# Cross-attention on eight cores: output projection in plain fp32, residual sums in pieces, values turned earlier

## The chip, the cores and the metric

The kernel runs on the 8 cores of one Trainium2 chip. Every core works on its own 256 of the 2048 query rows and on nothing of the others; no data passes between cores. The time is the device time of one execution in microseconds (us), set by the slowest core. The profile shows one execution on its slowest core, here core 4.

## The reference

One layer of grouped cross-attention with a residual and a layer norm, all in fp32 (B 4, 512 queries, 64 keys, width 512, 32 query heads and 8 key heads of 16):

```python
q = x @ Wq + bq;  k = ctx @ Wk + bk;  v = ctx @ Wv + bv
scores = einsum('bkgld,bksd->bkgls', q, k) / 4 + mask
attn = softmax(scores, axis=-1)
out = einsum('bkgls,bksd->bkgld', attn, v)     # heads put side by side
h = out @ Wo + bo + x
y = (h - mean(h)) * rsqrt(var(h) + 1e-6) * gamma + beta
```

## The kernel before, in words

The instructions of each engine are written out by hand in one list per engine; semaphores order the engines among each other. So each engine runs its list strictly in the order in which the source calls the helper functions, and moving a call moves everything behind it.

The 32 query heads are worked in NC = 4 groups c = 0..3, each of 8 heads, one per key head. The 256 rows are T, two tiles t of 128. Steps of one group, with the helper that issues them:

- `queries(c)` on TensorE (line 244): four fp32 products of 256 columns into one PSUM bank. Each fp32 product stands in the trace as two matmul records. `copy_queries(c)` on ScalarE (line 391) copies the result out with the bias.
- `scores(c)` on TensorE (line 268) adds query times key to the mask, which ScalarE has put into the bank with `place_mask` (line 409).
- `peaks(c)` and `max_parts(c)` on VectorE: a maximum per query (line 478), then three small operations on 128x16 elements (lines 494, 496, 498) that split the maximum into three bf16 parts, then a transpose (line 500). All of the small ones read two tensors of SBUF.
- `shift(c)` on TensorE (line 280) subtracts the maximum in PSUM; `exps(c)` on ScalarE (line 396) takes the exponentials.
- `outputs(c)` on TensorE (line 300) multiplies with the values; a column of ones beside them gives the sum. `invert_sums(c)` and `divide(c)` on VectorE (lines 512, 517) normalise.
- `turn_outputs(c)` on TensorE (line 315) transposes the result, so that it can be the stationary operand of the output projection.
- The output projection before: `o_high` on ScalarE (line 419, for the last group `last_o_high`, 424) copies the turned output rounded to fp32r, `o_low` on VectorE (line 522, `last_o_low`, 527) writes the remainder. The weight Wo is split the same way, `wo_high` on ScalarE (line 428) and `wo_low` on GpSimd (line 617). `project(c, t)` (lines 323 to 325) then does three fp32r products of 512 columns: high times high, high times low, low times high.

The residual: GpSimd adds bo to x (`res`, line 634, one instruction of 512 columns for each tile t), ScalarE puts the sum into the projection's bank with `place(t)` (line 415), and the projection adds onto it. The list of ScalarE holds `place(0)` behind `copy_queries(3)` and `place(1)` ahead of `exps(2)`.

The values: `values()` on TensorE (line 226), a copy that repeats and biases them on ScalarE (`vt_rep`, line 445, behind `copy_queries(1)` in its list), `turn_values()` on TensorE (line 233), and the block of values on VectorE (line 541). `warm_up` issues products with zeros (line 330) that compute nothing; two of them (FILL_X) stand between `turn_values` and `shift(0)`.

The end: `measure`, `centre` and `finish` on VectorE (lines 585 to 599) with two small GpSimd operations (640, 642) do the layer norm of a tile, and the sync engine stores it. The list of TensorE around the change:

```python
            queries(1, range(3, NK))
            turn_values()
            warm_up(ps_y[:, 1, :], FILL_X)
            shift(0)
            scores(1)
            queries(2)
            outputs(0)
            scores(2)
            shift(1)
            queries(3)
            outputs(1)
            turn_outputs(0)
            scores(3)
            shift(2)
```

Of the kernel before, what the change touches and what calls it, by code (L numbers as in the profile page):

```python
# [7 lines left out]
ALU = mybir.AluOpType  # L8
ACT = mybir.ActivationFunctionType
AX = mybir.AxisListType  # L10
F32 = mybir.dt.float32
F32R = mybir.dt.float32r
# [23 lines left out]
WARM_UP = 4  # L36
FILL_X = 2


# [15 lines left out]
def cross_attention(nc, head, first_a, first_b, wq, wv, wo, x_n, vec, out):  # L55
    with ExitStack() as ctx:
        def sb(name, shape, dt=F32):
            return ctx.enter_context(nc.sbuf_tensor(name, shape, dt))
# [4 lines left out]
        def sem(name):  # L63
            return ctx.enter_context(nc.semaphore(name))
# [12 lines left out]
        wo_raw = sb("wo_raw", [P, NC, D])  # L77
        wo_hi = sb("wo_hi", [P, NC, D], F32R)
        wo_lo = sb("wo_lo", [P, NC, D], F32R)
        res = sb("res", [P, NT, D])  # L80
# [13 lines left out]
        o_norm = sb("o_norm", [P, NC, NT, P])  # L94
        o_hi = sb("o_hi", [P, NC, T], F32R)
        o_lo = sb("o_lo", [P, NC, T], F32R)
        stats = sb("stats", [P, NT, 6])
# [39 lines left out]
        v_ready = sem("v_ready")  # L137
        wo_hi_ready = sem("wo_hi_ready")
        wo_lo_ready = sem("wo_lo_ready")
        q_done = sem("q_done")  # L140
# [12 lines left out]
        o_t_done = sem("o_t_done")  # L153
        o_hi_done = sem("o_hi_done")
        o_lo_done = sem("o_lo_done")
        y_opened = sem("y_opened")
# [18 lines left out]
        def turned_place(c, t):  # L175
            if c == NC - 1:
                return ps_s[:, 1, t, 0:P]
            return ps_w[:, t * P:(t + 1) * P]
# [32 lines left out]
        def _(pe):  # L211
# [94 lines left out]
            def turn_outputs(c, tiles=range(NT)):  # L306
                if c == 0:
                    pe.wait_ge(q_ready, NC)
                elif c < NC - 1:
                    pe.wait_ge(o_lo_done, NT * c)  # L310
                elif c == NC - 1:
                    pe.wait_ge(exp_done, QPC * NC)
                for t in tiles:
                    pe.wait_ge(o_norm_done, NT * c + t + 1)
                    nc.tensor.transpose(turned_place(c, t), o_norm[:, c, t, :], identity).then_inc(o_t_done, 1)

            def project(c, t):
                pe.wait_ge(wo_lo_ready, c + 1)
                if c == 0:
                    pe.wait_ge(placed, t + 1)  # L320
                pe.wait_ge(o_lo_done, NT * c + (t + 1 if c == NC - 1 else NT))
                oh, ol = (o[:, c, t * P:(t + 1) * P] for o in (o_hi, o_lo))
                mm(ps_y[:, t, :], oh, wo_hi[:, c, :], start=False, stop=False, skip_group_check=True)  # L323
                mm(ps_y[:, t, :], oh, wo_lo[:, c, :], start=False, stop=False, skip_group_check=True)  # L324
                last = mm(ps_y[:, t, :], ol, wo_hi[:, c, :], start=False, stop=c == NC - 1, skip_group_check=True)  # L325
                if c == NC - 1:
                    last.then_inc(y_done, 1)
# [5 lines left out]
            def warm_up(bank, n):  # L333
                for _ in range(n):
                    zero_bank(bank)
# [21 lines left out]
            turn_values()  # L357
            warm_up(ps_y[:, 1, :], FILL_X)
            shift(0)
# [26 lines left out]
        def _(act):  # L386
# [24 lines left out]
            def place(t):  # L411

                act.wait_ge(q_ready, t + 2)
                act.wait_ge(res_ready, t + 1)
                go(ps_y[:, t, :], res[:, t, :], ACT.Copy).then_inc(placed, 1)

            def o_high(c):
                act.wait_ge(o_t_done, NT * (c + 1))
                go(o_hi[:, c, :], ps_w[:, 0:T], ACT.Copy).then_inc(o_hi_done, NT)

            def last_o_high(t):
                c = NC - 1
                act.wait_ge(o_t_done, NT * c + t + 1)
                go(o_hi[:, c, t * P:(t + 1) * P], turned_place(c, t), ACT.Copy).then_inc(o_hi_done, 1)

            def wo_high(c):
                act.wait_ge(wo_in[c * 2 // NC], 16)
                go(wo_hi[:, c, :], wo_raw[:, c, :], ACT.Copy).then_inc(wo_hi_ready, 1)  # L428

# [4 lines left out]
            for q in range(QPC):  # L434
# [7 lines left out]
            copy_queries(0)  # L442
            copy_queries(1)
            act.wait_ge(vt_done, 1)
            go(vt_rep[:].rearrange("p h (g s) -> p h g s", g=KPQ),
               ps_o[:, 0:S].rearrange("p (h o s) -> p h o s", h=2, o=1).broadcast_to([P, 2, KPQ, HALF]),
               ACT.Identity, bias=early_sb[:, E_BV:E_BV + 1]).then_inc(vt_repeated, 1)
            exps(0)
            for q in range(QPC):
                place_mask(2, q)  # L450
            wo_high(0)
            copy_queries(2)
            wo_high(1)
            wo_high(2)
            exps(1)
# [4 lines left out]
            place(0)  # L460
            o_high(0)
            place(1)
            exps(2)
            o_high(1)
            wo_high(3)
            exps(3)
            o_high(2)
            for t in range(NT):
                last_o_high(t)

        @block.vector
        def _(dve):
            v = nc.vector

            def peaks(c):
# [5 lines left out]
            def max_parts(c):  # L481


                def column(part):
                    at = part * QPC
                    return max_cols[:, :, at:at + QPC].rearrange("p n q -> p q n")

                def upper(part):
                    at = part * QPC
                    words = max_cols[:].bitcast(BF16).rearrange("p n (e w) -> p n e w", w=2)  # L490
                    return words[:, :, at:at + QPC, 1].rearrange("p n q -> p q n")

                dve.wait_ge(half_max_done, QPC * (c + 1))
                v.tensor_tensor(column(0), half_max[:, :, 0, :], half_max[:, :, 1, :], ALU.max).then_inc(max_top_done, 1)
                dve.wait_ge(max_top_done, c + 1)
                v.tensor_tensor(column(1), column(0), upper(0), ALU.subtract).then_inc(max_mid_done, 1)  # L496
                dve.wait_ge(max_mid_done, c + 1)
                v.tensor_tensor(column(2), column(1), upper(1), ALU.subtract).then_inc(max_low_done, 1)  # L498
                dve.wait_ge(max_low_done, c + 1)
                v.transpose(max_rows[:, c, :], max_cols[:].rearrange("p n e -> p (n e)")).then_inc(max_ready, 1)  # L500
# [13 lines left out]
            def divide(c, tiles=slice(0, NT)):  # L514
# [3 lines left out]
                                sums.broadcast_to([P, n, HD]), ALU.mult).then_inc(o_norm_done, tiles.stop - tiles.start)  # L518

            def o_low(c):  # L520
                dve.wait_ge(o_hi_done, NT * (c + 1))
                v.tensor_tensor(o_lo[:, c, :], ps_w[:, 0:T], o_hi[:, c, :].bitcast(F32), ALU.subtract).then_inc(o_lo_done, NT)  # L522

            def last_o_low(t):
                c, cols = NC - 1, slice(t * P, (t + 1) * P)
                dve.wait_ge(o_hi_done, NT * c + t + 1)
                v.tensor_tensor(o_lo[:, c, cols], turned_place(c, t), o_hi[:, c, cols].bitcast(F32), ALU.subtract).then_inc(o_lo_done, 1)

# [40 lines left out]
            divide(1)  # L569
            o_low(0)  # L570
            peaks(3)
            max_parts(3)
            o_low(1)
            invert_sums(2)
            divide(2)
            o_low(2)
            invert_sums(3, slice(0, 1))
            divide(3, slice(0, 1))
            last_o_low(0)
            invert_sums(3, slice(1, 2))  # L580
# [22 lines left out]
            measure(0)  # L603
            last_o_low(1)
            centre(0)
# [6 lines left out]
        def _(pool):  # L612
            gp = nc.gpsimd

            def wo_low(c):
                pool.wait_ge(wo_hi_ready, c + 1)
                gp.tensor_tensor(wo_lo[:, c, :], wo_raw[:, c, :], wo_hi[:, c, :].bitcast(F32), ALU.subtract).then_inc(wo_lo_ready, 1)  # L617

# [10 lines left out]

            wo_low(0)  # L630
            pool.wait_ge(res_in, 16)
            pool.wait_ge(vec_in, 16)
            for t in range(NT):
                gp.tensor_tensor(res[:, t, :], res[:, t, :], vec_sb[:, 0, :], ALU.add).then_inc(res_ready, 1)  # L634
            for c in range(1, NC):
                wo_low(c)

            for t in range(NT):
                pool.wait_ge(mean_done, t + 1)
                gp.tensor_tensor(var_eps[:, t:t + 1], mean_var[:, t, 1:2], eps[:], ALU.add).then_inc(eps_done, 1)  # L640
                pool.wait_ge(eps_done, t + 1)
                gp.tensor_tensor(rstd[:, t:t + 1], var_eps[:, t:t + 1], neg_half[:], ALU.pow).then_inc(rstd_done, 1)
# [60 lines left out]
```

## Time and profile before

| | us |
|---|---|
| median of the two timed runs | 46.9 (46.4 and 47.4) |
| the profiled execution, its own time | 46.27 |
| span of its slowest core (core 4), first to last instruction | 44.5 |
| spans of the eight cores | 43.2 to 44.5 |
| busy on core 4: TensorE, VectorE, ScalarE, GpSimd | 35.2, 24.8, 17.2, 10.3 |

The span is what the trace shows; the 1.8 us between it and the execution's own time lie outside the recorded instructions. Sums are made within the span and then set against 46.27 us. A busy time of an engine is a mean over stages with different limits, so it doesn't tell alone what bounds a stage.

### The profile page before, as it was taken

The page shows a single profiled execution, that of the slowest core. Times are in us where ns is not written, and L with a number is a line of the kernel's source. Part 1 is how long each engine was busy: PE and PEld are TensorE (multiplying, and loading weights), DVE is VectorE, ACT ScalarE, POOL GpSimd, SP SyncE. Part 2 cuts the span into 40 slices and gives each one's busy share as a digit, 9 for nine tenths or more (in the row PEclk, how much of TensorE's full clock was granted, in tenths as well). Part 3 has the DMA queues.
Part 4 walks back from the last instruction along what each step waited for, and adds up shares of the span by engine and source line. Part 5 has one row for each costly group of instructions (what it writes and reads, how often), then busy time and mean ns, then how long its engine had stood idle before and what let it go on. Part 6 is the DMA issues. An engine that isn't in the chain of part 4 may idle for free.

```text
span 44.5 us, 741 instructions; the slowest of 8 cores (43.2 to 44.5 us)
## 1 busy us (share of the span) xinstructions
PE 35.2 (79%) x273; PEld 23.7 (53%) x273; DVE 24.8 (56%) x53; ACT 17.2 (39%) x35; POOL 10.3 (23%) x20
## 2 busy tenths in 40 slices
PE   1999999998999299999999996981977899930000
PEld 1333499765695236869586762661655677800000
DVE  0000425230198030999999999999525449888700
ACT  3900410774000729949199676910750211000000
POOL 5000320000000000074999930083000001406000
PEclk9999999999999999999999999999999999999998
DMA  0178999899999999740000000000000000006051
GB/s 0 41 207 249 289 193 276 243 321 334 385 359 219 243 206 197 293 201 26 0 0 0 0 0 0 0 0 0 0 15 0 0 0 7 0 0 236 0 180 56
DMA packets 2019, 5.31 MB, mean 119 GB/s; under 512 B 224, under 2 KB 480, under 8 KB 2016
## 3 DMA queue, kind: packets, MB, share of 16 engines
q1 hardware_dynamic: 2016, 5.27, 41.4%
q8 instruction: 2, 0.03, 0.3%
q14 instruction: 1, 0.01, 0.1%
HBM read 4.74 MB, written 0.52 MB: 118 GB/s over the span
## 4 chain that ended last, share of the span: by engine, by line
PE 50%; DVE 31%; issue 6%; ACT 3%; POOLq 1%; DVEq 1%; POOL 1%; ACTq 0%
DVE half_max L478 9%; DVE max_cols L496 6%; DVE max_cols L498 6%; PE ps_s L268 5%; PE ps_y L323 5%; PE ps_y L244 5%; PE ps_y L330 4%; PE ps_s L330 4%; PE ps_w L244 4%; PE ps_o L330 4%; PE ps_y L325 4%; PE ps_y L324 4%; PE ps_o L218 4%; PE ps_s L280 2%; PE ps_s L253 2%
## 5 line engine op out<-in xcount | busy, mean ns | idle before, releaser
L617 POOL TENSOR_TENSOR wo_lo<-wo_raw,wo_hi 128x512 fp32r<-128x512 f32 x4 | 5.0, 1268 | 16.4 <-ACT wo_hi L428 16.4
L478 DVE TRANSPOSE_TENSOR_REDUCE half_max<-ps_s 128x16 f32<-128x512 f32 x8 | 5.2, 694 | 4.3 <-PE ps_s L268 4.3
L396 ACT ACTIVATE probs<-ps_s 128x512 f32<-128x512 f32 x8 | 4.3, 594 | 5.0 <-PE ps_s L280 5.0
L268 PE MATMUL ps_s<-q_sb,k_blk 64*128 64x256 f32 x32 | 4.5, 401 | 0.1
L323 PE MATMUL ps_y<-wo_hi,o_hi 128*128 128x512 f32 x8 | 3.6, 444 | 0.7 <-DVE o_lo L522 0.5
L547 DVE TENSOR_TENSOR mask_pick<-early_sb 128x512 f32<-128x512 f32 x1 | 0.7, 693 | 5.1 <-DMA early_sb<-head 5.1
L268 PEld LDWEIGHTS ps_s<-q_sb,k_blk 64*128 64x128 f32 x32 | 2.8, 186 | 1.3 <-issue 1.1
L409 ACT ACTIVATE ps_s<-mask_sb 128x512 f32<-128x512 f32 x6 | 3.4, 601 | 0.1
L280 PE MATMUL ps_s<-max_rows,neg_pick 128*128 128x512 bf16 x8 | 2.5, 392 | 1.1 <-DVE max_rows L500 1.1
L325 PE MATMUL ps_y<-wo_hi,o_lo 128*128 128x512 f32 x8 | 3.2, 395 | 0.0
L324 PE MATMUL ps_y<-wo_lo,o_hi 128*128 128x512 f32 x8 | 3.2, 394 | 0.0
L300 PEld LDWEIGHTS ps_o<-v_blk,probs 128*64 128x64 f32 x80 | 2.6, 137 | 0.8 <-issue 0.8
L300 PE MATMUL ps_o<-v_blk,probs 128*64 128x68 f32 x80 | 3.0, 226 | 0.0
L496 DVE TENSOR_TENSOR max_cols<-max_cols 128x16 f32<-128x16 f32 x4 | 2.8, 690 | 0.1
L498 DVE TENSOR_TENSOR max_cols<-max_cols 128x16 f32<-128x16 f32 x4 | 2.8, 688 | 0.1
L634 POOL TENSOR_TENSOR res<-res,vec_sb 128x512 f32<-128x512 f32 x2 | 2.5, 1270 | 0.6 <-DMA res<-x_n 0.6
L330 PE MATMUL ps_y<-zeros 128*128 128x512 bf16 x7 | 2.6, 452 | 0.0
L330 PE MATMUL ps_s<-zeros 128*128 128x512 bf16 x4 | 1.9, 625 | 0.9 <-POOL zeros L619 0.9
L391 ACT ACTIVATE q_sb<-ps_y,early_sb 128x256 f32<-128x256 f32 x2 | 0.9, 474 | 4.2 <-PE ps_y L244 4.2
L640 POOL TENSOR_TENSOR var_eps<-mean_var,eps 128x1 f32<-128x1 f32 x2 | 0.4, 190 | 9.2 <-DVE mean_var L587 9.2
L244 PE MATMUL ps_y<-first_a_sb,wq_sb 128*128 128x256 f32 x8 | 2.5, 412 | 0.0
L428 ACT ACTIVATE wo_hi<-wo_raw 128x512 fp32r<-128x512 f32 x4 | 2.4, 623 | 0.0
(68 smaller groups left out, 59.3 us busy)
## 6 DMA issues: line engine op xcount, KB each, us to landing
wo_raw<-wo SPq DMA_DIRECT2D x2, 512.0 KB, 10.2
wq_sb<-wq SPq DMA_DIRECT2D x3, 256.0 KB, 8.7
vec_sb<-vec SPq DMA_DIRECT2D x1, 768.0 KB, 13.5
res<-x_n SPq DMA_DIRECT2D x1, 512.0 KB, 14.3
early_sb<-head SPq DMA_DIRECT2D x1, 472.0 KB, 4.3
first_a_sb<-first_a SPq DMA_DIRECT2D x1, 384.0 KB, 6.0
first_b_sb<-first_b SPq DMA_DIRECT2D x1, 384.0 KB, 7.4
wv_id_sb<-wv SPq DMA_DIRECT2D x1, 320.0 KB, 8.5
```

Source lines behind the costliest of these rows:

```text
L244: last = mm(query_bank(c)[:, 0:T], ws, xs, start=k == 0 and c in (0, 3), stop=k == NK - 1, skip_group_check=True)
L268: last = mm(ps_s[:, c % 2, q, half * T:(half + 1) * T], k_blk[rows_of(q), half, :], q_sb[rows_of(q), c, :], start=False, stop=True, skip_g ...
L300: last = mm(bank[rows_of(j), at:at + KPQ * VW], probs[:, c, q, half, toks], v_blk[:, half, q].rearrange("p g v -> p (g v)"), start=half == ...
L323: mm(ps_y[:, t, :], oh, wo_hi[:, c, :], start=False, stop=False, skip_group_check=True)
L324: mm(ps_y[:, t, :], oh, wo_lo[:, c, :], start=False, stop=False, skip_group_check=True)
L325: last = mm(ps_y[:, t, :], ol, wo_hi[:, c, :], start=False, stop=c == NC - 1, skip_group_check=True)
L330: return mm(bank, zeros[:, 0:1].broadcast_to([P, P]), zeros[:, 0:1].broadcast_to([P, D]), start=True, stop=True, skip_group_check=True)
L396: go(probs[:, c, q].rearrange("p h n -> p (h n)"), ps_s[:, c % 2, q, :], ACT.Exp).then_inc(exp_done, 1)
L478: v.tensor_reduce(half_max[:, q], ps_s[:, c % 2, q, :].rearrange("p (h n r) -> p h n r", h=2, r=BLK), AX.X, ALU.max, apply_transpose=True) ...
L496: v.tensor_tensor(column(1), column(0), upper(0), ALU.subtract).then_inc(max_mid_done, 1)
L498: v.tensor_tensor(column(2), column(1), upper(1), ALU.subtract).then_inc(max_low_done, 1)
L617: gp.tensor_tensor(wo_lo[:, c, :], wo_raw[:, c, :], wo_hi[:, c, :].bitcast(F32), ALU.subtract).then_inc(wo_lo_ready, 1)
```

## The change

The fp32r parts go: tiles `wo_hi`, `wo_lo`, `o_hi`, `o_lo` and the helpers that write them. The turned output is copied once, as fp32, by ScalarE, and each projection step is one plain fp32 product with the weight as it was loaded. GpSimd's residual sums are issued in PIECES = 4 pieces of 128 columns for each tile. ScalarE repeats the values ahead of copying the second group of queries, and the two products with zeros ahead of `shift(0)` go. The first small operation of `max_parts` is a reduction of one tensor instead of a maximum of two, and the order of the small operations' elements changes.

```diff
+PIECES = 4
             def project(c, t):
-                pe.wait_ge(wo_lo_ready, c + 1)
+                pe.wait_ge(wo_in[c * 2 // NC], 16)
                 if c == 0:
                     pe.wait_ge(placed, t + 1)
-                pe.wait_ge(o_lo_done, NT * c + (t + 1 if c == NC - 1 else NT))
-                oh, ol = (o[:, c, t * P:(t + 1) * P] for o in (o_hi, o_lo))
-                mm(ps_y[:, t, :], oh, wo_hi[:, c, :], start=False, stop=False, skip_group_check=True)
-                mm(ps_y[:, t, :], oh, wo_lo[:, c, :], start=False, stop=False, skip_group_check=True)
-                last = mm(ps_y[:, t, :], ol, wo_hi[:, c, :], start=False, stop=c == NC - 1, skip_group_check=True)
+                pe.wait_ge(o_t_ready, NT * c + (t + 1 if c == NC - 1 else NT))
+                last = mm(ps_y[:, t, :], o_t[:, c, t * P:(t + 1) * P], wo_raw[:, c, :], start=False, stop=c == NC - 1,
+                          skip_group_check=True)
...
             turn_values()
-            warm_up(ps_y[:, 1, :], FILL_X)
             shift(0)
...
-                act.wait_ge(res_ready, t + 1)
+                act.wait_ge(res_ready, PIECES * (t + 1))
                 go(ps_y[:, t, :], res[:, t, :], ACT.Copy).then_inc(placed, 1)
-            def o_high(c):
+            def copy_outputs(c):
                 act.wait_ge(o_t_done, NT * (c + 1))
-                go(o_hi[:, c, :], ps_w[:, 0:T], ACT.Copy).then_inc(o_hi_done, NT)
+                go(o_t[:, c, :], ps_w[:, 0:T], ACT.Copy).then_inc(o_t_ready, NT)
...
             copy_queries(0)
-            copy_queries(1)
             act.wait_ge(vt_done, 1)
             go(vt_rep[:].rearrange("p h (g s) -> p h g s", g=KPQ),
...
+            copy_queries(1)
             exps(0)
...
-            wo_high(0)
             copy_queries(2)
-            wo_high(1)
-            wo_high(2)
             exps(1)
...
-                v.tensor_tensor(column(0), half_max[:, :, 0, :], half_max[:, :, 1, :], ALU.max).then_inc(max_top_done, 1)
+                v.tensor_reduce(column(0), half_max[:].rearrange("p q h n -> p n q h"), AX.X, ALU.max).then_inc(max_top_done, 1)
...
             peaks(3)
             max_parts(3)
-            o_low(1)
             invert_sums(2)
             divide(2)
-            o_low(2)
             invert_sums(3, slice(0, 1))
             divide(3, slice(0, 1))
-            last_o_low(0)
...
-            wo_low(0)
             pool.wait_ge(res_in, 16)
             pool.wait_ge(vec_in, 16)
             for t in range(NT):
-                gp.tensor_tensor(res[:, t, :], res[:, t, :], vec_sb[:, 0, :], ALU.add).then_inc(res_ready, 1)
-            for c in range(1, NC):
-                wo_low(c)
+                for p in range(PIECES):
+                    cols = slice(p * D // PIECES, (p + 1) * D // PIECES)
+                    gp.tensor_tensor(res[:, t, cols], res[:, t, cols], vec_sb[:, 0, cols], ALU.add).then_inc(res_ready, 1)
```

## Rows read from the trace of the kernel before

**Rows 1.** Busy time by stage, core 4: us, then each engine's busy (instructions), clock, DMA.

```profile
22.00:27.00 5.00, 5.00 (x54) 3.50 (x52) 4.76 (x8) 3.85 (x8) 4.00 (x4) 1.00 0.00 0
27.00:31.00 4.00, 2.50 (x39) 1.75 (x39) 3.86 (x9) 1.99 (x4) 1.27 (x1) 1.00 0.00 0
31.00:36.30 5.30, 4.61 (x48) 3.20 (x48) 2.40 (x9) 1.75 (x4) 0.00 (x0) 1.00 0.01 3
```

**Rows 2.** Chain of waits in time, 13.9 to 16.6 us: start, us, what.

```profile
13.89 0.50 PE ps_y L244 x2
...
14.42 0.47 ACT q_sb L391
14.89 0.37 ACT vt_rep L445
...
15.31 0.44 PE ps_o L233 x2
15.75 0.43 PE ps_y L330 x2
16.18 0.45 PE ps_s L280 x2
```

**Rows 3.** Timeline, VectorE, first maximum: start, us, engine line op out<-in.

```profile
14.09 0.45 DVE L500 STREAM_TRANSPOSE max_rows<-max_cols 128x256 f32<-128x256 f32 x1
```

**Rows 4.** Timeline, TensorE, 22 to 27 us, the stretch without a stop.

```profile
22.18 1.02 PE L244 MATMUL ps_w<-first_a_sb,wq_sb 128*128 128x256 f32 x4
...
24.00 1.17 PE L300 MATMUL ps_o<-v_blk,probs 128*64 128x68 f32 x32
...
25.09 0.44 PE L315 MATMUL ps_w<-wv_id_sb,o_norm 128*128 128x128 f32 x2
...
25.46 1.13 PE L268 MATMUL ps_s<-q_sb,k_blk 64*128 64x256 f32 x8
...
26.58 0.62 PE L280 MATMUL ps_s<-max_rows,neg_pick 128*128 128x512 bf16 x2
```

**Rows 5.** Timeline, all engines, 27 to 31 us; in brackets idle before and releaser.

```profile
27.44 1.30 DVE L478 TRANSPOSE_TENSOR_REDUCE half_max<-ps_s 128x16 f32<-128x512 f32 x2
...
29.00 0.19 DVE L496 TENSOR_TENSOR max_cols<-max_cols 128x16 f32<-128x16 f32 x1
29.10 1.27 POOL L617 TENSOR_TENSOR wo_lo<-wo_raw,wo_hi 128x512 fp32r<-128x512 f32 x1 [3.10 <-ACT wo_hi L428]
29.23 1.18 DVE L498 TENSOR_TENSOR max_cols<-max_cols 128x16 f32<-128x16 f32 x1
30.44 0.45 DVE L500 STREAM_TRANSPOSE max_rows<-max_cols 128x256 f32<-128x256 f32 x1
...
30.94 0.62 PE L280 MATMUL ps_s<-max_rows,neg_pick 128*128 128x512 bf16 x2 [1.13 <-DVE max_rows L500]
```

**Rows 6.** Chain of waits in time: two plain fp32 products of 256 columns.

```profile
8.09 0.86 PE ps_w L244 x4
```

**Rows 7.** Timeline, projection steps in a run, and the first measurement of tile 1.

```profile
37.06 0.40 PE L323 MATMUL ps_y<-wo_hi,o_hi 128*128 128x512 f32 x1
...
37.76 0.40 PE L323 MATMUL ps_y<-wo_hi,o_hi 128*128 128x512 f32 x1
...
39.36 0.70 DVE L585 BATCH_NORM_STATS2 stats<-ps_y 128x6 f32<-128x512 f32 x1 [0.17 <-PE ps_y L325]
```

**Rows 8.** Timeline, GpSimd: the two residual sums.

```profile
21.04 2.50 POOL L634 TENSOR_TENSOR res<-res,vec_sb 128x512 f32<-128x512 f32 x2 [0.61 <-DMA res<-x_n]
```

**Rows 9.** Costliest groups on the page: GpSimd's smallest operation with two tensors.

```profile
L640 POOL TENSOR_TENSOR var_eps<-mean_var,eps 128x1 f32<-128x1 f32 x2 | 0.4, 190 | 9.2 <-DVE mean_var L587 9.2
```

**Rows 10.** Timeline, ScalarE: a residual placed, exponentials, a turned output copied.

```profile
25.91 0.60 ACT L415 ACTIVATE ps_y<-res 128x512 f32<-128x512 f32 x1
...
27.02 1.09 ACT L396 ACTIVATE probs<-ps_s 128x512 f32<-128x512 f32 x2 [0.51 <-PE ps_s L280]
...
32.59 0.38 ACT L419 ACTIVATE o_hi<-ps_w 128x256 fp32r<-128x256 f32 x1
```

More of the change, by code:

```diff
@@ L77, in cross_attention @@
         wo_raw = sb("wo_raw", [P, NC, D])
-        wo_hi = sb("wo_hi", [P, NC, D], F32R)
-        wo_lo = sb("wo_lo", [P, NC, D], F32R)
         res = sb("res", [P, NT, D])
@@ L94, in cross_attention @@
         o_norm = sb("o_norm", [P, NC, NT, P])
-        o_hi = sb("o_hi", [P, NC, T], F32R)
-        o_lo = sb("o_lo", [P, NC, T], F32R)
+        o_t = sb("o_t", [P, NC, T])
         stats = sb("stats", [P, NT, 6])
@@ L137, in cross_attention @@
         v_ready = sem("v_ready")
-        wo_hi_ready = sem("wo_hi_ready")
-        wo_lo_ready = sem("wo_lo_ready")
         q_done = sem("q_done")
@@ L153, in cross_attention @@
         o_t_done = sem("o_t_done")
-        o_hi_done = sem("o_hi_done")
-        o_lo_done = sem("o_lo_done")
+        o_t_ready = sem("o_t_ready")
         y_opened = sem("y_opened")
@@ L309, in turn_outputs @@
                 elif c < NC - 1:
-                    pe.wait_ge(o_lo_done, NT * c)
+                    pe.wait_ge(o_t_ready, NT * c)
                 elif c == NC - 1:
@@ L413, in place, with copy_last_outputs @@
                 act.wait_ge(q_ready, t + 2)
-                act.wait_ge(res_ready, t + 1)
+                act.wait_ge(res_ready, PIECES * (t + 1))
                 go(ps_y[:, t, :], res[:, t, :], ACT.Copy).then_inc(placed, 1)
-            def o_high(c):
+            def copy_outputs(c):
                 act.wait_ge(o_t_done, NT * (c + 1))
-                go(o_hi[:, c, :], ps_w[:, 0:T], ACT.Copy).then_inc(o_hi_done, NT)
-            def last_o_high(t):
+                go(o_t[:, c, :], ps_w[:, 0:T], ACT.Copy).then_inc(o_t_ready, NT)
+            def copy_last_outputs(t):
                 c = NC - 1
                 act.wait_ge(o_t_done, NT * c + t + 1)
[L424 to L428, printed above, removed]
+                go(o_t[:, c, t * P:(t + 1) * P], turned_place(c, t), ACT.Copy).then_inc(o_t_ready, 1)
             act.wait_ge(zeroed, 2)
@@ L460, in _ @@
             place(0)
-            o_high(0)
+            copy_outputs(0)
             place(1)
             exps(2)
-            o_high(1)
-            wo_high(3)
+            copy_outputs(1)
             exps(3)
-            o_high(2)
+            copy_outputs(2)
             for t in range(NT):
-                last_o_high(t)
+                copy_last_outputs(t)
         @block.vector
@@ L473, in _, with column, upper @@
             v = nc.vector
+            def column(part):
+                at = part * QPC
+                return max_cols[:, :, at:at + QPC]
+            def upper(part):
+                at = part * QPC
+                words = max_cols[:].bitcast(BF16).rearrange("p n (e w) -> p n e w", w=2)
+                return words[:, :, at:at + QPC, 1]
             def peaks(c):
@@ L481, in max_parts @@
             def max_parts(c):
[L484 to L491, printed above, removed]
                 dve.wait_ge(half_max_done, QPC * (c + 1))
-                v.tensor_tensor(column(0), half_max[:, :, 0, :], half_max[:, :, 1, :], ALU.max).then_inc(max_top_done, 1)
+                v.tensor_reduce(column(0), half_max[:].rearrange("p q h n -> p n q h"), AX.X, ALU.max).then_inc(max_top_done, 1)
                 dve.wait_ge(max_top_done, c + 1)
@@ L518, in divide @@
                                 sums.broadcast_to([P, n, HD]), ALU.mult).then_inc(o_norm_done, tiles.stop - tiles.start)
[L520 to L527, printed above, removed]
             def k_block():
@@ L569, in _ @@
             divide(1)
-            o_low(0)
             peaks(3)
             max_parts(3)
-            o_low(1)
             invert_sums(2)
             divide(2)
-            o_low(2)
             invert_sums(3, slice(0, 1))
             divide(3, slice(0, 1))
-            last_o_low(0)
             invert_sums(3, slice(1, 2))
@@ L603, in _ @@
             measure(0)
-            last_o_low(1)
             centre(0)
@@ L613, in _ @@
             gp = nc.gpsimd
-            def wo_low(c):
-                pool.wait_ge(wo_hi_ready, c + 1)
-                gp.tensor_tensor(wo_lo[:, c, :], wo_raw[:, c, :], wo_hi[:, c, :].bitcast(F32), ALU.subtract).then_inc(wo_lo_ready, 1)
             gp.memset(zeros[:], 0.0).then_inc(zeros_ready, 1)
```

## Prediction, before the change was run

> **What bounds the kernel now.** I read the busy times by stage first, then the chain of waits in order of time, then the timelines of TensorE and VectorE side by side. From 22 to 27 us TensorE is busy for 5.00 of 5.00 us: it is the bound. From 27 to 31 us it is busy for only 2.50 of 4.00 us, from 31 to 36.3 for 4.61 of 5.30, so 1.50 + 0.69 = 2.19 us of waiting stand behind `shift(2)` [rows 1]. The longest wait, 1.13 us, is `shift(3)` waiting for the transposed maximum [rows 5]. Its cause is two rows higher: line 498 takes 1.18 us, its twin on line 496 just before took 0.19, and between their starts GpSimd began `wo_low`, which ends at 29.10 + 1.27 = 30.37; line 498 ends at 30.41 [rows 5]. A small VectorE operation that reads two SBUF tensors is held until GpSimd's instruction ends. This pattern stands four times for about 1 us, but the three earlier ones (19 to 26 us) lie beside a TensorE that never stops, and cost nothing. Ahead of that, the chain shows a stop at the values: TensorE ends the second queries at 13.89 + 0.50 = 14.39 and turns the values at 15.31, because ScalarE copies the queries first (14.42) and repeats the values second (14.89); two products with zeros (0.43) follow before `shift(0)` at 16.18 [rows 2].
>
> **Values ahead of the queries' copy, and the zeros.** `values()` ends at 13.89, so ScalarE can repeat them by about 14.38 (0.47 with its start) and TensorE turns them at 14.42, right behind the queries: 0.89 us of its wait go. The zeros take 0.43 more off the list [rows 2]. Next is `shift(0)`: 14.42 + 0.44 = 14.86, and the maximum it needs is ready at 14.09 + 0.45 = 14.54 [rows 3]. The queries' copy, now second on ScalarE, runs 14.41 to 14.89 beside the turning; `scores(1)` wants it at 14.86 + 0.45 = 15.31. So this part gives 0.89 + 0.43 = 1.32 us, and since TensorE doesn't stop between here and 26.58, `shift(2)` comes 1.32 earlier, at 25.26 [rows 4]. If the copy or the maximum were 0.4 us later, that much would come back. What the zeros cover: after the 0.92 us stop they took 0.43 for two times 512 bf16 columns, which is the 2.4 GHz level [rows 2]; the stop had not lowered the clock, and it goes anyway.
>
> **Products.** Two plain fp32 products of 256 columns take 0.86 us [rows 6], so one of 512 columns takes 0.86. The three fp32r products take 37.76 - 37.06 = 0.70 [rows 7]. Each of the 8 steps grows by 0.16, 1.28 in all, and all of it lies on TensorE's path behind `shift(2)`. Where a step stands between other work I add a change-over of 0.10: four queries of 0.43 took 22.18 to 24.00, 1.82 and not 1.72 [rows 4]. Bounds for it: 0 and, from that row, 0.1.
>
> **The parts of high and low.** ScalarE loses four copies of Wo, VectorE five remainders, GpSimd four remainders. What counts is that line 498 is not held at 29.23 and the remainder no longer stands between copy and product; the 2.19 us of waits [rows 1] go if nothing else is late. I check this by laying TensorE's list out from `shift(2)` at 25.26, with these steps: shift 0.45 [rows 2], turn 0.37, outputs 1.09, half of them for one tile (0.19, 0.55) [rows 4], product 0.96 alone and 0.86 in a run. Turn(1) 25.71, project(0,0) 26.08, outputs(2) 27.04, shift(3) 28.13, project(1,0) 28.58, turn(2) 29.54, outputs(3, tile 0) 29.91, project(2,0) 30.46, turn 31.42, outputs(3, tile 1) 31.61, project(3,0) 32.16, turn 33.12, then four products from 33.31 with one change-over: 33.31 + 0.10 + 4 x 0.86 = 36.85.
>
> What must keep pace:
> - `shift(3)`: peaks from 25.26, 1.30 + 3 x 0.22 + 0.45 = 27.67 [rows 5], wanted at 28.13. GpSimd has nothing left there.
> - `outputs(2)`: exponentials start 27.02 - 26.58 = 0.44 after the shift and take 1.09 [rows 4, 10]: 25.70 to 26.79, wanted at 27.04, slack 0.25.
> - `project(2,0)`: turned at 29.91, copied by ScalarE in 0.38 and two handovers [rows 10]: 30.35, wanted at 30.46. This and the copy before project(3,0) have 0.1 us of slack each; 0.15 late apiece would cost 0.3.
>
> **The residual sums.** They can't move: x_n lands at 21.04 [rows 8], so all that is now earlier comes nearer to them. One sum of 512 columns takes 1.25 [rows 8], the 128x1 operation 0.19 [rows 9]. A piece of 128 columns lies between 0.32 (a quarter) and 1.25 (no saving at all). I take the straight line through both rows, 0.19 + 127 x (1.25 - 0.19) / 511 = 0.45, since it is the only size between that both rows support. Eight pieces and some 0.4 of standing behind VectorE: 21.04 + 3.6 + 0.4 = 25.0. ScalarE needs the second placement (0.60) ahead of `exps(2)` at 25.70, so by 25.10 [rows 10]: just hidden. On the other side, VectorE's third set of small operations (about 21.7) meets these pieces; lines 496 and 498 are held by at most one piece each, and the maximum is ready by 23.8, wanted at 25.26. The reduction that replaces the first maximum reads one tensor, and I count it like the operation before it, 0.2. Were VectorE kept out until the last piece (25.0), it would be ready at 25.0 + 3 x 0.22 + 0.45 = 26.1: `shift(2)` 0.85 late; this is the bad end of that edit.
>
> **The clock.** The granted clock is 1.00 in each of these stages, with TensorE busy throughout the first [rows 1]. The Trainium skill (TensorE: Matmul & The Clock Gate, Seeing it yourself) speaks against counting on that: for sustained dense matmul on all cores it says to budget 1.95 GHz rather than 2.4. By that rule the sum would be about 49.0 us, as an estimate: 22.4 us of TensorE's path times 2.4/1.95 - 1 is 5.2. The trace doesn't agree: 1.00 in its densest 5 us [rows 1].
>
> **The sum.** TensorE ends 36.85 where it ended 39.33, 0.03 ahead of the measurement at 39.36 [rows 7]; what comes behind that (layer norm and store) is the same. -2.48 us: -1.32 values and zeros, -2.19 waits, +1.28 products, and -0.25 for change-overs that are smaller than now. Against the profiled execution 46.27 - 2.48 = 43.8. The timed runs were at 46.4 and 47.4, 0.1 to 1.1 above that execution; the forecast stands against 46.27, and the range leaves room above for this. A measurement of this kernel can tell about 2% from no change, 0.9 us: faster is below 45.35, slower above 47.2.
>
> **Rivals.**
> - *VectorE starved by the pieces.* Eight instructions back to back, and VectorE gets no turn between. For it: each hold seen so far lasted until GpSimd's instruction ended [rows 5]. Against: a hold ended at each instruction's end, not at the end of a series. 43.8 + 0.85 = 44.65. Chance 0.12.
> - *Values don't bring the scores forward,* because the queries' copy, now second, ends late or something else holds `shift(0)`: 43.8 + 1.32 = 45.1. Against it, 0.3 to 0.4 us of slack on both [rows 2, 3]. Chance 0.07.
> - *The pieces cost nearly what whole sums cost.* The place is ScalarE's list: `place(1)` stands ahead of `exps(2)` and `copy_outputs(1)`, and all of TensorE's rest waits for these. It begins to cost where the sums end after 25.10 + 0.25 = 25.35, (25.35 - 21.04) / 8 = 0.54 a piece. At 0.70 the sums end at 26.64 + 0.4 and the time is 45.5, no change. At 0.54 + 3.4/8 = 0.96 it passes 47.2, and at 1.25 (21.04 + 10.0 = 31.04, 5.7 late) it is 49.5, slower than before. For it: the fixed part of a GpSimd instruction is known only from a 128x1 row [rows 9]. Against it: the same row. Chance 0.05 for the mild form, 0.02 for the slow one.
> - *The granted clock falls.* After the change TensorE hardly stops from 14.42 to 36.85, so a clock share g costs 22.4 x (1/g - 1): over 1.55 us (no change) below 0.935, over 3.4 us (slower) below 0.87. At 0.81 it is 43.8 + 5.2 = 49.0. Against it the 1.00 of all stages [rows 1]. This is the mechanism that the skill's sentence above speaks for. Chance 0.03 slower, 0.02 no change.
>
> **How the numbers follow.** The likeliest, 0.69, is 43.8, with 43.2 (no change-overs, 0.1 x 5) to 44.4 (two late copies) as its own range. The starved VectorE (44.65) and values that gain nothing (45.1) are faster by over 2% too: 0.69 + 0.12 + 0.07 = 0.88, and a little of the mild piece rival makes 0.89. No change takes 0.06, slower 0.05. The range runs from 43.0, a little beyond the lower end, to 45.2, which takes in the first two rivals and the offset of the timed runs.
>
> **What would show it.** Right: lines 496 and 498 near 0.19 apart from the third set; values turned near 14.4 and no zeros behind; `shift(3)` near 28.1 without a wait; projection steps 0.86 apart in the last run; tile 1 measured near 36.9. Wrong: residual pieces over 0.54 us with ScalarE waiting ahead of `place(1)`; a granted clock below 1.00 between 14 and 37 us; TensorE idle ahead of `shift(2)` or `shift(3)`; projection steps longer than 0.9.

## The result, and the profile after

The changed kernel takes 44.79 us (median of 11 runs, 44.46 to 46.04) against 46.77 before (10 runs): ratio 0.960, 95% interval 0.954 to 0.965. Ratios compare the fast executions alone, medians and ranges take in all: in a few executions single cores fall behind, or the four cores of a die show a mean granted clock of 0.85 to 0.87 (one of the kernel before, 49.23 us, and one of run 3, 48.26 us). The forecast was 43.8 us and faster by more than 2%; the gain is there, but 46.77 x 0.0402 = 1.88 us where 2.48 was forecast, a quarter less. The profiled executions stand at 44.79 after and 46.27 before, their spans at 43.0 and 44.5.

The start differs between cores and runs with the inputs. So I compare a stretch within each core: from the first scores on TensorE to VectorE's measurement of tile 1, called the *stretch* below. It was 27.32 to 28.76 us on the eight cores before (mean 28.30; 39.36 [rows 7] - 10.86 = 28.50 on the profiled one). After, it is 25.91 on six cores, 25.92 and 26.05 on the others (mean 25.93). The slowest core after is core 5; its first scores start at 11.52, 0.66 later than on the core profiled before. Busy times by stage on it, with the same columns as [rows 1]:

```profile
17.00:22.00 5.00, 5.00 (x55) 3.84 (x54) 3.82 (x10) 1.87 (x4) 1.26 (x4) 1.00 0.41 147
22.00:25.00 3.00, 3.00 (x43) 2.33 (x43) 1.91 (x6) 2.50 (x7) 2.11 (x6) 1.00 0.00 0
25.00:29.00 4.00, 4.00 (x48) 2.44 (x49) 2.93 (x8) 2.24 (x5) 0.00 (x0) 1.00 0.00 0
29.00:33.00 4.00, 4.00 (x42) 2.35 (x41) 1.16 (x5) 1.75 (x4) 0.00 (x0) 1.00 0.02 4
```

TensorE no longer stops: where it had 1.50 and 0.69 us of waits [rows 1] it is busy for 4.00 of 4.00, at a granted clock of 1.00. The chain of waits of the same core, start, us, what:

```profile
13.71 0.85 PE ps_o L221 x8
14.56 0.02 issue
14.59 0.48 ACT vt_rep L432
15.07 0.04 issue
15.12 0.44 PE ps_o L228 x2
15.55 0.45 PE ps_s L275 x2
...
33.96 3.45 PE ps_y L317 x8
...
38.66 0.60 POOLq L57
39.26 0.03 issue
39.29 0.02 DVEq L568
39.31 0.47 issue
39.78 0.48 DVE y L571
```

Against [rows 2]: the values are repeated right when they are ready, and `shift(0)` follows their turning without zeros. Four plain products in a run take 3.45 us, 0.86 each. And near the end stands something that wasn't forecast: VectorE's last step, which needs `rstd` (one over the standard deviation, from GpSimd), waits 0.47 us for nothing that the chain shows. Before, the same five steps read so:

```profile
40.58 0.60 POOLq L56
41.19 0.03 issue
41.21 0.02 DVEq L596
41.23 0.04 issue
41.28 0.48 DVE y L599
```

The step starts 0.10 us after the end of `rstd` on all eight cores before, and 0.53 to 0.54 after.

The wait ahead of `shift(3)` is gone, and the rows that answer to [rows 5] are these (lines 481 and 483 are now the second and third small operations):

```profile
25.90 0.63 PE L275 MATMUL ps_s<-max_rows,neg_pick 128*128 128x512 bf16 x2
26.00 1.31 DVE L473 TRANSPOSE_TENSOR_REDUCE half_max<-ps_s 128x16 f32<-128x512 f32 x2 [0.56 <-PE ps_s L263]
...
27.59 0.18 DVE L481 TENSOR_TENSOR max_cols<-max_cols 128x16 f32<-128x16 f32 x1
27.80 0.18 DVE L483 TENSOR_TENSOR max_cols<-max_cols 128x16 f32<-128x16 f32 x1
28.01 0.45 DVE L485 STREAM_TRANSPOSE max_rows<-max_cols 128x256 f32<-128x256 f32 x1
...
28.64 0.62 PE L275 MATMUL ps_s<-max_rows,neg_pick 128*128 128x512 bf16 x2
```

### The profile page after: what moved, and what is told of

Read it like the earlier page. It is cut to its first block, busy times and chain, and to the rows that moved or that the text cites. A ratio compares the mean times of both kernels' runs of the same rounds, so it can differ in the third digit from the quotient of the medians.

```text
span 43.0 us, 711 instructions; the slowest of 8 cores (41.8 to 43.0 us)
## 1 busy us (share of the span) xinstructions
PE 35.5 (83%) x263; PEld 21.4 (50%) x263; DVE 19.8 (46%) x48; ACT 15.2 (35%) x31; POOL 6.2 (14%) x22
## 4 chain that ended last, share of the span: by engine, by line
PE 60%; DMA 20%; DVE 3%; SPq 3%; issue 2%; POOLq 1%; ACT 1%; DVEq 1%; POOL 0%
DMA wq_sb<-wq 20%; PE ps_y L317 17%; PE ps_s L263 10%; PE ps_y L239 9%; PE ps_o L295 7%; PE ps_s L275 5%; PE ps_w L239 4%; PE ps_s L295 4%; PE ps_o L221 2%; PE ps_w L310 2%; DVE stats L557 2%; POOLq L57 1%; ACT vt_rep L432 1%; DVE y L571 1%; PE ps_o L228 1%
## 5 line engine op out<-in xcount | busy, mean ns | idle before, releaser
L317 PE MATMUL ps_y<-wo_raw,o_t 128*128 128x512 f32 x16 | 7.8, 604 | 0.0
L603 POOL TENSOR_TENSOR res<-res,vec_sb 128x128 f32<-128x128 f32 x8 | 3.4, 452 | 14.0 <-DMA res<-x_n 14.0
L317 PEld LDWEIGHTS ps_y<-wo_raw,o_t 128*128 128x128 f32 x16 | 2.7, 189 | 1.8 <-issue 1.4
L239 PE MATMUL ps_y<-first_b_sb,wq_sb 128*128 128x256 f32 x8 | 2.3, 386 | 0.0
L295 PEld LDWEIGHTS ps_s<-v_blk,probs 128*64 128x64 f32 x48 | 1.6, 137 | 1.1 <-ACT probs L388 0.8
L497 DVE RECIPROCAL rsum<-ps_o 128x16 f32<-128x16 f32 (+1 forms) x3 | 0.7, 241 | 2.9 <-PE ps_o L295 2.9
L323 PE MATMUL ps_y<-zeros 128*128 128x512 bf16 x5 | 2.0, 481 | 0.0
L557 DVE BATCH_NORM_STATS2 stats<-ps_y 128x6 f32<-128x512 f32 x2 | 1.4, 699 | 1.4 <-PE ps_y L317 1.4
L571 DVE SCALAR_TENSOR_TENSOR y<-centred,rstd,vec_sb 128x256 f32<-128x256 f32 (+1 forms) x3 | 1.6, 572 | 0.9 <-POOL rstd L608 0.9
L423 ACT ACTIVATE neg_pick<-early_sb 128x128 bf16<-128x128 f32 x2 | 0.7, 396 | 3.7 <-DMA early_sb<-head 3.7
```

Of the source, the lines that this page charges most:

```text
L239: last = mm(query_bank(c)[:, 0:T], ws, xs, start=k == 0 and c in (0, 3), stop=k == NK - 1, skip_group_check=True)
L295: last = mm(bank[rows_of(j), at:at + KPQ * VW], probs[:, c, q, half, toks], v_blk[:, half, q].rearrange("p g v -> p (g v)"), start=half == ...
L317: last = mm(ps_y[:, t, :], o_t[:, c, t * P:(t + 1) * P], wo_raw[:, c, :], start=False, stop=c == NC - 1, skip_group_check=True)
L323: return mm(bank, zeros[:, 0:1].broadcast_to([P, P]), zeros[:, 0:1].broadcast_to([P, D]), start=True, stop=True, skip_group_check=True)
L557: v.bn_stats(stats[:, t, :], ps_y[:, t, :]).then_inc(stats_done, 1)
L571: v.scalar_tensor_tensor(y[:, t, cols], centred[:, t, cols], rstd[:, t:t + 1], vec_sb[:, 2, cols], ALU.mult, ALU.add).then_inc(y_ready[t], 1)
```

## The experiments

"Step delay" is the time from the end of `rstd` to the start of tile 1's last step; x_n is the residual's input, which GpSimd's sums wait for. The code cuts leave out lines at "...".

**1. The projection alone.** The changed kernel with these undone, and with them the order of the small operations' elements:

```diff
-PIECES = 4
+PIECES = 1
...
+            warm_up(ps_y[:, 1, :], FILL_X)
             shift(0)
...
+            copy_queries(1)
             act.wait_ge(vt_done, 1)
...
-            copy_queries(1)
...
-                v.tensor_reduce(column(0), half_max[:].rearrange("p q h n -> p n q h"), AX.X, ALU.max)
+                v.tensor_tensor(column(0), half_max[:, :, 0, :], half_max[:, :, 1, :], ALU.max)
```

> Plain fp32 projection alone, on the old order: the values behind the second queries' copy, the two products with zeros, whole residual sums, the maximum of two tensors. I measure from the first scores on TensorE to the measurement of tile 1 on VectorE, mean of the eight cores: 28.30 us before, 25.93 after. Theory (the terms add up): the part ahead of shift(2) gives 1.32, the projection the rest, so 25.93 + 1.32 = 27.25 here. Rival (the projection by itself is worth nothing, since its products are longer and the whole residual sums hold VectorE): 28.3. In the end, tile 1's last step starts 0.10 us after its rstd before and 0.52 after, on all cores. Theory (it depends on how many instructions VectorE's list holds): 0.52 here, since the list is as long as after the change. Time: ratio to before 0.986 by the theory, 1.00 or above by the rival.

Measured: stretch 27.20 (27.19 to 27.20), step delay 0.51 to 0.53, ratio 0.988 (0.976 to 1.000). The theory gave 27.25, 0.52 and 0.986.

**2. The front alone**, on the kernel before:

```diff
-            copy_queries(1)
             act.wait_ge(vt_done, 1)
...
+            copy_queries(1)
...
             turn_values()
-            warm_up(ps_y[:, 1, :], FILL_X)
             shift(0)
```

> The kernel before with the values turned ahead of the second queries' copy and without the two products with zeros, nothing else. First scores to measurement of tile 1, 28.30 before. Theory: shift(1) comes 1.3 earlier, but VectorE's holds behind GpSimd stay, and the residual sums can't start before x_n lands, so part of the 1.32 goes back into waits of TensorE ahead of shift(2) and shift(3): 27.6, between 27.1 and 28.0. Rival (the parts simply add): 28.30 - 1.32 = 26.98. Start of tile 1's last step after rstd: 0.10 as before. Time: ratio 0.985 by the theory, 0.972 by the rival.

Measured: stretch 27.45 (27.02 to 27.89 by core), step delay 0.10, ratio 0.987 (0.978 to 0.995). First scores to `shift(1)` took 9.56 to 9.57 us on every core, 1.29 less than the 10.85 of most cores before, but `shift(2)` followed between 14.38 and 15.13, since the third set of small operations stays behind GpSimd. On core 6, where it came latest, this set reads:

```profile
22.32 1.11 DVE L493 TENSOR_TENSOR max_cols<-half_max 128x16 f32<-128x16 f32 x1
23.46 1.20 DVE L495 TENSOR_TENSOR max_cols<-max_cols 128x16 f32<-128x16 f32 x1
24.70 1.19 DVE L497 TENSOR_TENSOR max_cols<-max_cols 128x16 f32<-128x16 f32 x1
```

Three operations of 0.19 us each were held, 3.5 us in a row. The gains alone, 28.30 - 27.45 = 0.85 and 28.30 - 27.20 = 1.10, don't add to 28.30 - 25.93 = 2.37. On top of the projection the front is worth its full 27.20 - 25.91 = 1.29; by itself it loses 0.44 of that to the holds.

**3. Five more instructions on VectorE:**

```diff
+            for n in range(5):
+                v.memset(spare[:, n:n + 1], 0.0)
             dve.wait_ge(head_in, 16)
```

> The changed kernel with five memsets of one element per partition at the head of VectorE's list, where it has nothing to do until the first load lands. They compute nothing that is used. Theory (the 0.42 us that tile 1's last step now waits hang on where its instruction stands in VectorE's list): the list is as long as before the change again, the step starts 0.10 us after rstd instead of 0.52, and the time is 0.4 us less than after the change, ratio to before 0.951. Rival (the wait comes from something else at the end, such as GpSimd's or the store's): 0.52 stays and the ratio is 0.960. The stretch from first scores to tile 1's measurement stays 25.93 by both.

Measured: stretch 25.92, step delay 0.09 to 0.10, ratio 0.952 (0.941 to 0.962). The 0.42 us didn't vanish; they moved to tile 0's last step, off the path. VectorE on the slowest core (`rstd` of tile 0 ended at 35.73):

```profile
36.26 0.75 DVE L574 SCALAR_TENSOR_TENSOR y<-centred,rstd,vec_sb 128x512 f32<-128x512 f32 x1 [0.64 <-POOL rstd L611]
...
39.32 0.88 DVE L574 SCALAR_TENSOR_TENSOR y<-centred,rstd,vec_sb 128x256 f32<-128x256 f32 x2 [0.23 <-POOL rstd L611]
```

**4. Whole residual sums:** PIECES = 1 in the changed kernel, nothing else.

> The changed kernel with each residual sum as one instruction of 512 columns again. Theory: the third set of VectorE's small operations is held up to 1.25 us per operation, its maximum comes up to 1 us later than now, but shift(2) wants it only 2 us later, so first scores to tile 1's measurement stays 25.9 and the ratio to before 0.960. Rival (the pieces are needed to keep shift(2) on time): 26.3 or more, ratio 0.97.

Measured: stretch 25.91 on all cores (25.91 to 25.92). Operations of the third set were held up to 1.21 us, and it cost nothing. The pieces give nothing here. There is no ratio with an interval; the four executions took 44.73 (the profiled one) to 46.88 us.

**5. Only GpSimd's remainders of Wo in pieces**, on the kernel before:

```diff
-                gp.tensor_tensor(wo_lo[:, c, :], wo_raw[:, c, :], wo_hi[:, c, :].bitcast(F32), ALU.subtract).then_inc(wo_lo_ready, 1)
+                for p in range(4):
+                    cols = slice(p * P, (p + 1) * P)
+                    gp.tensor_tensor(wo_lo[:, c, cols], wo_raw[:, c, cols], wo_hi[:, c, cols].bitcast(F32), ALU.subtract).then_inc(wo_lo_ready, 1)
...
-                pe.wait_ge(wo_lo_ready, c + 1)
+                pe.wait_ge(wo_lo_ready, 4 * (c + 1))
```

> The kernel before with each of GpSimd's four remainders of Wo as four instructions of 128 columns; all else as before. Theory (a VectorE operation with two SBUF inputs is held to the end of the GpSimd instruction at hand): lines 496 and 498 are held 0.4 us at most instead of 1.0, shift(3) comes 0.6 to 1.0 earlier, and first scores to tile 1's measurement is 27.5 us, between 27.3 and 27.8, instead of 28.30; ratio 0.983. Rival (the hold lasts to the end of GpSimd's series, or the waits of TensorE come from the remainders of the outputs on VectorE): 28.3 and ratio 1.00.

Measured: stretch 26.73 (26.71 to 26.76), a gain of 1.57 and not 0.8; the direction was the theory's, the size was outside its range. The timeline on the slowest core, which answers to [rows 5]:

```profile
27.18 1.31 DVE L478 TRANSPOSE_TENSOR_REDUCE half_max<-ps_s 128x16 f32<-128x512 f32 x2
...
28.75 0.19 DVE L496 TENSOR_TENSOR max_cols<-max_cols 128x16 f32<-128x16 f32 x1
...
28.98 0.19 DVE L498 TENSOR_TENSOR max_cols<-max_cols 128x16 f32<-128x16 f32 x1
29.20 0.45 DVE L500 STREAM_TRANSPOSE max_rows<-max_cols 128x256 f32<-128x256 f32 x1
...
29.76 0.62 PE L280 MATMUL ps_s<-max_rows,neg_pick 128*128 128x512 bf16 x2
```

The peaks start 0.09 us after `shift(2)` (27.09 there), where before they started 27.44 - 26.58 = 0.86 after it [rows 4, 5]. So the holds of the third set also cost time: they kept VectorE from the fourth set. The profiled execution took 45.02 us, the four 44.93 to 48.38; there is no ratio with an interval.

**6. The zeros back** in the changed kernel, two `warm_up` products ahead of `shift(0)`.

> The changed kernel with the two products with zeros ahead of shift(0) again. Theory (TensorE's list is the bound from there to the end): first scores to shift(0) is 3.87 + 0.43 = 4.30, and all that follows is 0.43 later, tile 1's measurement 26.34 instead of 25.91; ratio to before 0.969. Rival (the zeros fall into slack that is refilled before the end): 25.9 and 0.960. The granted clock is 1.00 in all stages up to TensorE's last product by both.

Measured: first scores to `shift(0)` 4.30 to 4.32, stretch 26.35, ratio 0.966 (0.956 to 0.975). The zeros are worth 0.43, the values' order the remaining 0.86 of 1.29.

**7. The maximum of two tensors** in the changed kernel, in place of the reduction of one.

> The changed kernel with the maximum of two SBUF tensors in place of the reduction of one, in the third set of small operations meeting GpSimd's pieces. Theory: the operation is held for the rest of one piece at most (0.2 to 0.5 us instead of 0.21 throughout), the maximum has over 1 us to spare ahead of shift(2), and first scores to tile 1's measurement stays 25.9. Rival (the one-tensor form is needed): 26.1 or more.

Measured: the stretch is 25.91 on all cores. In the third set the two-tensor maximum took 0.18 to 0.52 us by core; the one-tensor reduction beside the same pieces takes 0.20 to 0.21 on every core.

**8. Three more instructions on VectorE**, as in run 3 but three.

> The changed kernel with three memsets at the head of VectorE's list; with five, the wait of 0.42 us left tile 1's last step and appeared ahead of tile 0's, which stands five instructions earlier in the list. Theory (the wait belongs to a fixed place in VectorE's code): with three it appears three instructions ahead of tile 1's last step, at the aggregation of tile 1's statistics (line 559 in the changed kernel), which then starts 0.45 us after the statistics end instead of 0.03; both last steps start 0.10 after rstd; as this place is on the path, span and time stay as after the change. Rival (it belongs to the steps that wait for GpSimd's rstd): it is ahead of one of the two last steps.

Measured: a miss for both. The step delay is 0.10 for both tiles, and the aggregation follows the statistics at once, 0.03 us after their end: the 0.42 us are nowhere to be seen, time 44.18 us. Another thing shows instead: on two cores `shift(3)` came 0.58 and 0.21 us late. ScalarE on the slowest core, where x_n landed late:

```profile
24.11 0.60 ACT L408 ACTIVATE ps_y<-res 128x512 f32<-128x512 f32 x1 [0.83 <-POOL res L606]
...
25.75 0.60 ACT L408 ACTIVATE ps_y<-res 128x512 f32<-128x512 f32 x1 [0.73 <-POOL res L606]
26.28 1.06 ACT L389 ACTIVATE probs<-ps_s 128x512 f32<-128x512 f32 x2
```

This is the place that the third rival named, reached by a late load and not by dear pieces.

**9. Pieces and front together, projection as before:** the edits of runs 5 and 2 in one kernel.

> The kernel before with GpSimd's remainders of Wo in four instructions each (as in the fifth run) and with the values turned ahead of the second queries' copy and no products with zeros; the projection stays three fp32r products. Theory (once the holds are short, TensorE's list is the bound and the two gains add): first scores to tile 1's measurement is 26.73 - 1.32 = 25.41 us, up to 25.9 on a core where x_n lands late, against 25.91 after the change; tile 1's last step starts 0.10 after rstd; ratio to before 0.938, below the changed kernel's 0.960. Rival (the plain fp32 projection is needed to keep the shortened front's gain, as in the second run, where 0.47 of 1.32 was lost): 25.9 or more, ratio 0.95.

Measured: stretch 25.43 to 25.46 on all cores, step delay 0.10 to 0.11; 43.63 us in the profiled execution, median of six 45.0 against 47.1, with one or two cores over 1 us behind the others in most runs.

**10. Mixed projection.** The changed kernel with groups 0 and 1 (SPLIT = 2) in three fp32r products and groups 2 and 3 in plain fp32, remainders of Wo in pieces ahead of whole residual sums:

```diff
+                if c < SPLIT:
+                    pe.wait_ge(wo_lo_ready, 4 * (c + 1))
+                    pe.wait_ge(o_lo_done, NT * (c + 1))
+                    oh, ol = (o[:, c, t * P:(t + 1) * P] for o in (o_hi, o_lo))
+                    mm(ps_y[:, t, :], oh, wo_hi[:, c, :], start=False, stop=False, skip_group_check=True)
+                    mm(ps_y[:, t, :], oh, wo_lo[:, c, :], start=False, stop=False, skip_group_check=True)
+                    mm(ps_y[:, t, :], ol, wo_hi[:, c, :], start=False, stop=False, skip_group_check=True)
+                    return
```

> The changed kernel with the first two of the four groups projected in three fp32r products (GpSimd's remainders of Wo in pieces, ahead of whole residual sums) and the last two in plain fp32, so that the remainder of the outputs is made only where TensorE doesn't wait for it. Theory (four products 0.16 us shorter each, nothing else on the path): first scores to tile 1's measurement 25.91 - 0.64 = 25.27 us; ratio to before 0.945, or 0.936 if the wait ahead of tile 1's last step goes with the longer list of VectorE. Rival (the remainders on VectorE come late for the turning and the products, as they did before the change): 25.9 or more.

Measured: stretch 25.34 to 25.47 (mean 25.37), step delay 0.10, profiled execution 44.19 us, median of six 45.11. The four shorter products give 0.56 of the 0.64. Within 0.1 us of run 9.

**11. Nine more instructions on VectorE.**

> The changed kernel with nine memsets at the head of VectorE's list. With none the wait of 0.42 us stands ahead of tile 1's last step, with five ahead of tile 0's, with three nowhere to be seen. Theory (a fixed place in the code costs 0.42 us only where the instruction in front of it is a wait of its own, since then the code behind isn't loaded while VectorE waits): with nine the place falls on the statistics of tile 0, which have a second wait in front of them, and they start 0.44 us after TensorE's product ends instead of 0.02; all else as after the change without the wait at the end. Rival (only the two steps that wait for GpSimd's rstd can show it): it is nowhere to be seen.

Measured: tile 0's statistics start 0.44 us after TensorE's product, on all cores; the idle ahead of them is 1.00 us where it was 0.58, and both last steps start 0.09 to 0.11 after `rstd`. The stretch is 25.91 or 25.92 on six cores and 26.12 and 26.51 on the two where x_n landed latest; the time was 45.82 us, and core 7, the slowest, had its first scores only at 13.01. Core 1 of this run:

```profile
34.91 0.70 DVE L560 BATCH_NORM_STATS2 stats<-ps_y 128x6 f32<-128x512 f32 x1 [1.00 <-PE ps_y L318]
```

**12. Run 9 again**, for its time.

> The ninth kernel once more, for its time: there, first scores to tile 1's measurement was 25.45 us on all cores, but in five of the six timed runs one or two cores were over a microsecond longer than the rest. Theory (the gain of 28.30 - 25.45 = 2.85 us is there in every run, and what sticks out is a core whose inputs land late): the median core span is 2.8 to 3.0 us below that of the kernel before, first scores to the measurement is 25.45 again, and the ratio is 0.94 to 0.955. Rival (the shorter kernel makes late cores more frequent or later, so that a part of the gain is lost in every run): the median core span is 2.8 lower, but the ratio stays at 0.96 or above.

Measured: ratio 0.946 (0.937 to 0.955), median core span 41.35 against 44.1; the stretch is 25.44 at the least, 25.61 in the mean of the eight cores, and 26.45 on core 7, where x_n landed 11.0 us after the first scores and the whole residual sums held the third set for 1.30 and 1.19 us. The gain in the median core is 2.75, just under the 2.8 to 3.0 of the theory. Against the kernel before this version is faster by 5.4%, against 4.0% for the changed one; the two intervals just touch (0.955 and 0.954), so that it beats the changed kernel too rests on the stretch and the step delay, not on the ratio alone.

## Why the prediction was right, and where it missed

- **Values ahead of the copy, no zeros: 1.32 forecast, 1.29 measured** (first scores to `shift(0)` 5.16 before, 3.87 after). Run 6 splits it into 0.43 and 0.86.
- **Products of 0.86 us, plus 0.16 each: right** (3.45 / 4 above).
- **The 2.19 us of waits go: right**, and the list laid out by hand fits: `shift(3)` 2.74 us after `shift(2)` (25.90 and 28.64) where 2.87 was forecast, the last product's end 11.51 after `shift(2)` where 11.59 was.
- **The three earlier holds "cost nothing": wrong.** That sentence looked at TensorE's waits in that stretch only. The two holds of the third set kept VectorE from the fourth set's peaks, 0.86 - 0.09 = 0.77 us late; run 5 gave 1.57 us by shortening holds, and the hold that the sentence counted was worth 0.99 (1.18 - 0.19). The layout had it right without saying so, since it started the peaks at the end of the scores.
- **The residual pieces: 0.45 forecast, 3.37 / 8 = 0.42 measured**, hidden in the stretch on seven cores of eight; the eighth, where x_n landed latest, lost 0.14. Run 4 shows that whole sums would have cost nothing. Pieces lengthen the sums from 2.5 to 3.37 us, and a late core pays this: in run 4 core 7 began its whole sums 11.50 us after the first scores and its stretch stayed at 25.91; in run 8 core 0 began its pieces 11.47 after, and its stretch was 26.50. The sums of the two, run 4 first:

```profile
22.31 2.52 POOL L603 TENSOR_TENSOR res<-res,vec_sb 128x512 f32<-128x512 f32 x2 [16.27 <-DMA res<-x_n]
22.27 3.39 POOL L606 TENSOR_TENSOR res<-res,vec_sb 128x128 f32<-128x128 f32 x8 [16.27 <-DMA res<-x_n]
```

- **VectorE starved, dear pieces, values without effect, a lower clock: none of the four rivals came.** The hold is for one instruction at a time: the second and third small operations took 0.40 us at most beside pieces in the changed kernel, 0.49 in run 6. The Trainium skill (GPSIMD Engine Reference, Key points) says that GpSimd shares its SBUF interfaces with VectorE and contends with instructions that have two SBUF inputs or run in a two-port mode; the trace agrees, 0.19 against 1.18 us for two tensors, and beside the same pieces the one-tensor reduction of the changed kernel took 0.20 to 0.21 us where run 7's two-tensor form took up to 0.52. Of a lower clock under the denser products nothing was seen in the profiled execution: the granted clock is 1.00 in the four stages from 17 to 33 us, with TensorE busy throughout.
- **What comes behind the measurement "is the same": wrong, and the largest miss.** The last step waits 0.42 us longer. Runs 3, 8 and 11 show that this hangs on how many instructions stand ahead in VectorE's list: with none more it is ahead of tile 1's last step, with five ahead of tile 0's, with nine ahead of tile 0's statistics, with three hidden. One thing in the traces moves along: near the end of its span every core has one packet of 0.01 MB on q14, a queue that the profile calls instruction. With none, five and nine more it starts 0.63 to 0.97 us after the delayed step, on all cores; with three it starts 0.38 to 0.43 after the end of tile 0's last step, where VectorE waits 0.81 us for the product anyway. In the kernel before it starts 0.11 to 0.44 us into tile 0's centring, and no step is late. The queue's line for the slowest core, after the change from 39.78 to 40.78 us and in run 8 from 36.49 to 37.30:

```profile
q14 instruction: 1, 0.01, 3.8%
q14 instruction: 1, 0.01, 4.0%
```

So the 0.42 us belong to a place of the list, and close behind it instructions are fetched, by the queue's name. The packet starts later than the delayed step, so that step doesn't wait for this packet. That it waits for code at all is argued and not shown, and what the 0.42 us are spent on stays open.

- **The sum.** On the mean of the cores -2.37 (stretch) + 0.42 (last step) = -1.95; measured -1.88 (46.77 x 0.0402). Between the two profiled executions: -2.59 + 0.42 + 0.66 (the later start of the slowest core) = -1.51, measured -1.48. The forecast of -2.48 lacked the 0.42 and stood on an execution that was 0.5 us under the later median. The profiled execution is 1.0 us above the forecast of 43.8: 0.42 for the last step and 0.66 for the later start, less the 0.11 by which the stretch fell further than forecast. That 44.79 still lies in the range is luck in this part: it is above the 44.4 of the likeliest case, and the room above that was left for two rivals that didn't come and for the offset of the timed runs, not for the last step.

What the plain fp32 projection itself is worth: with the holds gone in both, run 1 (plain products, 27.20) stands 27.20 - 26.73 = 0.47 us behind run 5 (three products, pieces), and the changed kernel 25.91 - 25.44 = 0.47 behind run 9; the step delay of 0.42 comes on top. So the gain of this edit came from taking the long GpSimd instructions out of VectorE's way, and the products gave part of it back.

## What to carry to other kernels

Read which instruction ends at the same moment as a stretched one: a 0.19 us operation that ends with another engine's 1.27 us instruction is held by it, and cutting that instruction into pieces may be worth more than removing the work. A hold that ends before the next visible wait can still cost, if the held engine is late for its next job. When a change alters the number of instructions in a list, look for idle time near the end that nothing releases, and move it with a few empty instructions ahead of the list.

## What the runs showed of the hardware that was not expected

The place in VectorE's list that costs 0.42 us is the one above. The other is the late core. In run 7 two cores had their first scores at 13.40 and 13.04 us, against 9.64 to 11.00 on the other six, and the time was 46.61 us though the stretch was 25.91 everywhere. Stages of one of them, core 0:

```profile
0.00:6.60 6.60, 4.17 (x10) 1.34 (x10) 0.00 (x0) 1.49 (x2) 0.66 (x9) 1.00 0.63 160
6.60:9.00 2.40, 2.32 (x16) 2.30 (x17) 1.30 (x3) 0.69 (x2) 0.65 (x1) 0.80 0.91 273
9.00:11.50 2.50, 2.50 (x8) 1.65 (x6) 0.69 (x1) 1.72 (x3) 0.00 (x0) 0.51 1.01 284
11.50:13.40 1.90, 1.72 (x9) 1.17 (x7) 0.00 (x0) 0.47 (x1) 0.00 (x0) 1.00 0.98 257
```

TensorE had waited 1.62 us for the first load, and the granted clock then fell to 0.51, the 1.2 GHz level, until 11.5 us: four matmul records of the first queries took 1.91 us instead of 1.02. One core that starts so sets the time of all eight, and no edit behind the first scores touches it.
